# Expert stage of a routed decoder layer: 40 blocks of 128 rows in place of 24 blocks of 256

## The diff under test

The block has 128 rows (`SW`), and there are 40 blocks, which is again enough for any routing. `up` still runs 48 matmuls for a block, each with 128 moving columns instead of 256; `down` runs 24 instead of 48. The hidden layer of a block fills two PSUM banks instead of four, so that two blocks have a set each (`bank[2 * p + h]`), and the gelu output `e_h` becomes two buffers. Semaphore counts follow: `up` and gelu hand over half a block at a time (four chunks of 128 columns each) and wait for the block two back instead of one back. Loads, stores, transposes and evictions have half the size, and there are 40 of each.

```diff
...
-SW = 2 * P
-ST = SW // P
+SW = P
+HB2 = IC // 2
 
 SLOT_BLOCKS = B * P * TOP // SW + E
...
-        e_h = wk[:, 0:IC * SW]
+        e_h = [wk[:, i * IC * SW:(i + 1) * IC * SW] for i in range(2)]
...
             def fload(n, half, p, old):
                 if old:
                     sp.wait_ge(f_turn, n - 1)
-                sp.dma_start(e_xb[p].rearrange("p (r w) -> p r w", r=ST),
-                             xs[bass.ts(n, SW), :].rearrange("(r p) w -> p r w", p=P)).then_inc(f_ld[p], 16)
+                sp.dma_start(e_xb[p], xs[bass.ts(n, SW), :]).then_inc(f_ld[p], 16)
...
-                sp.dma_start(ys[bass.ts(n, SW), :].rearrange("(r p) d -> p r d", p=P),
-                             e_y[p].rearrange("p (r d) -> p r d", r=ST)).then_inc(f_st[p], 16)
+                sp.dma_start(ys[bass.ts(n, SW), :], e_y[p]).then_inc(f_st[p], 16)
...
             def up(n, e, p, early):
 
                 pe.wait_ge(f_tev, n + 1)
                 for m in range(IC):
-                    if m % 2 == 0 and not early:
-                        pe.wait_ge(f_gelu, 4 * n - 3 + m // 2)
-                    dst = bank[m // 2][:, (m % 2) * SW:(m % 2 + 1) * SW]
+                    h = m // HB2
+                    if m % HB2 == 0 and not early:
+                        pe.wait_ge(f_gelu, 2 * n - 3 + h)
+                    dst = bank[2 * p + h][:, (m % HB2) * SW:(m % HB2 + 1) * SW]
                     for c in range(DC):
                         w = w1x[:, bass.ds(e * (2 * DC * I) + c * I + m * P, P)]
                         mm(dst, w, e_xT[p][:, c * SW:(c + 1) * SW], start=(c == 0), stop=False)
...
-                    if m % 2 == 1:
+                    if m % HB2 == HB2 - 1:
                         last.then_inc(f_g1, 1)
 
             def down(n, e, p, early):
 
                 if not early:
                     pe.wait_ge(f_yev, n - 1)
-                for r in range(ST):
-                    for m in range(IC):
...
+                dst = bank[4 + p][:, 0:D]
+                for m in range(IC):
+                    if m % HB2 == 0:
+                        pe.wait_ge(f_lo, 2 * n + m // HB2 + 1)
+                    w = w2x[:, bass.ds(e * (IC * 2 * D) + m * 2 * D, 2 * D)]
+                    hi, lo = e_hi[p][:, m * SW:(m + 1) * SW], e_lo[p][:, m * SW:(m + 1) * SW]
+                    mm(dst, hi, w[:, 0:D], start=(m == 0), stop=False)
+                    mm(dst, hi, w[:, D:2 * D].bitcast(F16), start=False, stop=False)
+                    last = mm(dst, lo, w[:, 0:D], start=False, stop=(m == IC - 1))
                 last.then_inc(f_g2, 1)
...
-                up(n, e_n, 1, False)
+                up(n, e_n, 1, first)
                 turn(n + 1, half, 0, False)
...
-            def fgelu(n, early):
+            def fgelu(n, p, early):
                 e = act.value_load(bexp[0:1, bass.ds(n, 1)], min_val=0, max_val=E - 1)
                 for m in range(IC):
-                    if m % 2 == 0:
-                        act.wait_ge(f_g1, 4 * n + 1 + m // 2)
-                    if m % (IC // 2) == 0 and not early:
-                        act.wait_ge(f_lo, 2 * n - 1 + m // (IC // 2))
-                    last = A(e_h[:, m * SW:(m + 1) * SW], bank[m // 2][:, (m % 2) * SW:(m % 2 + 1) * SW], ACT.Gelu,
+                    h = m // HB2
+                    if m % HB2 == 0:
+                        act.wait_ge(f_g1, 2 * n + 1 + h)
+                        if not early:
+                            act.wait_ge(f_lo, 2 * n - 3 + h)
+                    last = A(e_h[p][:, m * SW:(m + 1) * SW], bank[2 * p + h][:, (m % HB2) * SW:(m % HB2 + 1) * SW], ACT.Gelu,
                              bias=b1s[:, bass.ds(e * IC + m, 1)])
...
```

More of the change, by code:

```diff
@@ L177, in build @@
         XTf = XT[:].rearrange("p c t -> p (c t)")
-        e_h = wk[:, 0:IC * SW]
+        e_h = [wk[:, i * IC * SW:(i + 1) * IC * SW] for i in range(2)]
         e_hi = [XTf[:, i * I:(i + 1) * I].bitcast(BF16) for i in range(2)]
         e_lo = [XTf[:, (2 + i) * I:(3 + i) * I].bitcast(F16) for i in range(2)]
-        e_xb = [stg[:, i * ST * D:(i + 1) * ST * D].bitcast(BF16) for i in range(2)]
-        e_xT = [stg[:, (2 + i) * ST * D:(3 + i) * ST * D].bitcast(BF16) for i in range(2)]
-        e_y = [wk[:, IC * SW + i * ST * D:IC * SW + (i + 1) * ST * D] for i in range(2)]
+        e_xb = [stg[:, i * D:(i + 1) * D].bitcast(BF16) for i in range(2)]
+        e_xT = [stg[:, (2 + i) * D:(3 + i) * D].bitcast(BF16) for i in range(2)]
+        e_y = [wk[:, 2 * IC * SW + i * D:2 * IC * SW + (i + 1) * D] for i in range(2)]
         RING = 8
@@ L273, in _ @@
             sp.wait_ge(r_zero, 1)
-            sp.dma_start(xs.rearrange("(n p) w -> p n w", p=P), zrow.unsqueeze(1).broadcast_to([P, SB * ST, 2 * D])).then_inc(r_zero, 16)
+            sp.dma_start(xs.rearrange("(n p) w -> p n w", p=P), zrow.unsqueeze(1).broadcast_to([P, SB, 2 * D])).then_inc(r_zero, 16)
             def load_context(b):
@@ L757, in turn @@
                     for c in range(DC):
-                        for r in range(ST):
-                            last = nc.tensor.transpose(
-                                bank[6][:].bitcast(dt)[:, ((part * DC + c) * ST + r) * P:((part * DC + c) * ST + r + 1) * P],
-                                e_xb[p].bitcast(dt)[:, (r * 2 + part) * D + c * P:(r * 2 + part) * D + (c + 1) * P], one[:])
+                        k = part * DC + c
+                        last = nc.tensor.transpose(bank[6][:].bitcast(dt)[:, k * P:(k + 1) * P],
+                                                   e_xb[p].bitcast(dt)[:, k * P:(k + 1) * P], one[:])
                 last.then_inc(f_turn, 1)
@@ L1037, in _ @@
             A(caT, bank[7][:], ACT.Copy).then_inc(r_caTev, 1)
-            def fgelu(n, early):
+            def fgelu(n, p, early):
                 e = act.value_load(bexp[0:1, bass.ds(n, 1)], min_val=0, max_val=E - 1)
                 for m in range(IC):
-                    if m % 2 == 0:
-                        act.wait_ge(f_g1, 4 * n + 1 + m // 2)
-                    if m % (IC // 2) == 0 and not early:
-                        act.wait_ge(f_lo, 2 * n - 1 + m // (IC // 2))
-                    last = A(e_h[:, m * SW:(m + 1) * SW], bank[m // 2][:, (m % 2) * SW:(m % 2 + 1) * SW], ACT.Gelu,
+                    h = m // HB2
[4 more added lines that the diff above has]
+                    last = A(e_h[p][:, m * SW:(m + 1) * SW], bank[2 * p + h][:, (m % HB2) * SW:(m % HB2 + 1) * SW], ACT.Gelu,
                              bias=b1s[:, bass.ds(e * IC + m, 1)])
-                    if m % 2 == 1:
+                    if m % HB2 == HB2 - 1:
                         last.then_inc(f_gelu, 1)
             act.wait_ge(r_meta, 1)
-            fgelu(0, True)
-            with act.Fori(1, SB) as n:
-                fgelu(n, False)
+            fgelu(0, 0, True)
+            fgelu(1, 1, True)
+            with act.Fori(1, SB // 2) as i:
+                fgelu(2 * i, 0, False)
+                fgelu(2 * i + 1, 1, False)
             for q in range(len(LN_AFTER)):
@@ L1415, in xTev @@
                 dve.wait_ge(f_turn, n + 1)
-                V.tensor_copy(e_xT[p].bitcast(U16), bank[6][:].bitcast(U16)).then_inc(f_tev, 1)
+                V.tensor_copy(e_xT[p].bitcast(U16), bank[6][:].bitcast(U16)[:, 0:2 * DC * P]).then_inc(f_tev, 1)
             def split(n, p, early):
@@ L1421, in split @@
                 for h in range(2):
-                    dve.wait_ge(f_gelu, 4 * n + 2 * h + 2)
+                    dve.wait_ge(f_gelu, 2 * n + h + 1)
                     if not early:
@@ L1425, in split @@
                     sl = slice(h * half, (h + 1) * half)
-                    V.tensor_copy(e_hi[p][:, sl], e_h[:, sl]).then_inc(f_hi, 1)
+                    V.tensor_copy(e_hi[p][:, sl], e_h[p][:, sl]).then_inc(f_hi, 1)
                     dve.wait_ge(f_hi, 2 * n + h + 1)
-                    V.tensor_tensor(out=e_lo[p][:, sl], in0=e_h[:, sl], in1=e_hi[p][:, sl], op=ALU.subtract).then_inc(f_lo, 1)
+                    V.tensor_tensor(out=e_lo[p][:, sl], in0=e_h[p][:, sl], in1=e_hi[p][:, sl], op=ALU.subtract).then_inc(f_lo, 1)
             def yev(n, half, p, early):
@@ L1433, in yev @@
                     dve.wait_ge(f_st[p], 16 * half)
-                V.tensor_copy(e_y[p], bank[4 + p][:]).then_inc(f_yev, 1)
+                V.tensor_copy(e_y[p], bank[4 + p][:, 0:D]).then_inc(f_yev, 1)
             def fstep(n, half, p):
```

## The computation

```python
logits = _gelu(x @ rw1) @ rw2
probs = jax.nn.softmax(logits, axis=-1)
wgt, idx = jax.lax.top_k(probs, TOP_K)          # TOP_K = 2
for e in range(E):                              # E = 8
    Ye = _gelu(x @ w1[e] + b1[e]) @ w2[e] + b2[e]
    Ce = _gelu(b1[e]) @ w2[e] + b2[e]
    for k in range(TOP_K):
        mask = idx[..., k] == e
        active = jnp.any(mask).astype(x.dtype)
        term = jnp.where(mask[..., None], Ye, Ce)
        out = out + active * wgt[..., k:k + 1] * term
x = _layernorm(x + out, axis=-1)
```

## Where the time went without the edit

| | before |
|---|---|
| time, median of 3 runs | 725.09 us (723.5 to 725.15) |
| span of the profiled execution | 723.4 us |
| TensorE matmul busy | 576.9 us, 80% of the span |
| TensorE weight load busy | 475.0 us, 66% |
| VectorE busy | 388.8 us, 54% |
| ScalarE busy | 272.7 us, 38% |
| chain that ended last, share of TensorE | 73% |

### Profiler output for the unedited kernel

How to read it: one execution, slowest core, us unless ns; L and a number is a source line. 1 busy time by engine, 2 the same in 40 slices (tenths; PEclk the granted TensorE clock), 3 DMA queues, 4 the chain that set the end, 5 groups by cost and what they waited for, 6 DMA issues and landing times.

```text
span 723.4 us, 15965 instructions
## 1 busy us (share of the span) xinstructions
PE 576.9 (80%) x5566; PEld 475.0 (66%) x5567; DVE 388.8 (54%) x772; ACT 272.7 (38%) x555; POOL 175.6 (24%) x166
## 2 busy tenths in 40 slices
PE   4757789999999999963002899999999999997440
PEld 4636467777777877752002688989989989986110
DVE  0163845888888888855400345345445345342664
ACT  0011634676777767762000332322322322321022
POOL 1900212244352443510673000000000000000773
PEclk9976575999999999975555899999999999999555
DMA  8910021113122131200233010111111111100343
GB/s 288 356 45 0 1 92 61 62 63 122 60 91 89 60 119 60 89 1 0 73 108 96 15 47 29 58 58 43 58 38 35 58 58 43 58 29 30 108 135 115
DMA packets 41710, 53.36 MB, mean 74 GB/s; under 512 B 3920, under 2 KB 36848, under 8 KB 41424
## 3 DMA queue, kind: packets, MB, share of 16 engines
q1 hardware_dynamic: 38272, 42.33, 17.9%
q0 software_dynamic: 3120, 8.52, 3.7%
q10 hardware_dynamic: 288, 2.10, 0.8%
HBM read 34.06 MB, written 18.87 MB: 73 GB/s over the span
## 4 chain that ended last, share of the span: by engine, by line
PE 73%; DVE 8%; POOL 8%; issue 5%; DMA 3%; ACT 2%; POOLq 0%; ACTq 0%; SPq 0%; DVEq 0%
PE bank L773 6%; PE bank L774 6%; PE bank L777 6%; PE bank L793 6%; PE bank L795 6%; PE bank L794 6%; POOL x_by_slot L419 4%; PE bank L617 4%; POOL work L435 3%; PE bank L603 3%; PE bank L613 3%; PE bank L598 2%; PE bank L605 2%; PE bank L604 2%; PE bank L666 2%
## 5 line engine op out<-in xcount | busy, mean ns | idle before, releaser
L1047 ACT ACTIVATE work<-bank,b1s 128x256 f32<-128x256 f32 x192 | 80.2, 470 | 175.9 <-PE bank L777 175.9
L793 PE MATMUL bank<-w_hi_bf_lo_f,XT 128*128 x384 | 104.7, 273 | 0.0
L794 PE MATMUL bank<-w_hi_bf_lo_f,XT 128*128 x384 | 104.7, 273 | 0.0
L795 PE MATMUL bank<-w_hi_bf_lo_f,XT 128*128 x384 | 104.7, 273 | 0.0
L773 PE MATMUL bank<-stage,w_hi_bf_lo_f 128*128 128x256 bf16 x384 | 96.8, 278 | 4.2 <-DVE stage L1416 4.2
L1416 DVE COPY stage<-bank 128x1024 uint16<-128x1024 uint16 x24 | 16.6, 691 | 154.4 <-PE bank L759 154.4
L389 POOL TENSOR_TENSOR w_hi_bf_lo_f<-stage,w_hi_bf_lo_f 128x1024 f32 (+1 forms) x32 | 68.2, 2131 | 128.3 <-ACT w_hi_bf_lo_f L961 128.3
L774 PE MATMUL bank<-stage,w_hi_bf_lo_f 128*128 128x256 f16 x384 | 96.7, 278 | 0.0
L777 PE MATMUL bank<-stage,w_hi_bf_lo_f 128*128 128x256 bf16 x384 | 74.8, 277 | 0.0
L424 POOL DMA_INDIRECT XT<-y_by_slot,zidx x1 | 1.0, 984 | 279.7 <-DMA y_by_slot<-work 279.7
L1428 DVE TENSOR_TENSOR XT<-work,XT 128x1024 f16<-128x1024 f32 x48 | 58.8, 1225 | 1.7
(11 more groups left out here) (247 smaller groups left out, 1359.3 us busy)
## 6 DMA issues: line engine op xcount, KB each, us to landing
stage<-in_w SPq DMA_DIRECT2D x32, 512.0 KB, 3.4
x_by_slot<-w_hi_bf_lo_f SPq DMA_DIRECT2D x1, 6144.0 KB, 22.6
stage<-x_by_slot SPq DMA_DIRECT2D x24, 256.0 KB, 2.8
y_by_slot<-work SPq DMA_DIRECT2D x24, 256.0 KB, 2.2
XT<-in_xT ACTq DMA_DIRECT2D x2, 1024.0 KB, 6.4
X<-in_x SPq DMA_DIRECT2D x1, 2048.0 KB, 11.6
out_x<-X SPq DMA_DIRECT2D x16, 128.0 KB, 1.7
w_hi_bf_lo_f<-in_wqx SPq DMA_DIRECT2D x1, 512.0 KB, 7.6
```

Of the source, the lines that this page charges most:

```text
L793: mm(dst, hi, w[:, 0:D], start=(m == 0), stop=False)
L794: mm(dst, hi, w[:, D:2 * D].bitcast(F16), start=False, stop=False)
L795: last = mm(dst, lo, w[:, 0:D], start=False, stop=(m == IC - 1))
L1047: last = A(e_h[:, m * SW:(m + 1) * SW], bank[m // 2][:, (m % 2) * SW:(m % 2 + 1) * SW], ACT.Gelu, bias=b1s[:, bass.ds(e * IC + m, 1)])
```

## Forecast, written ahead of the run

The prediction took TensorE to bound the expert stage. From 725 us it took 40 us for the new blocks, added 10 us of load stall and took off 3 us at the first and last block: 692 us, range 680 to 718.

## Measured

The edit cost 5.1% of the run time.

The changed kernel takes 760.51 us (median; 759.88 to 760.72) against 724.3 us before, measured beside it: ratio 1.0509, 95% interval 1.0464 to 1.0554. It is 5% slower; 692 us were forecast, with a range up to 718.

What follows compares the result with a forecast made beforehand.

Steps and rivals of the forecast that it cites:

- load stall: Expert stage, every second block's load: issued after the previous output eviction and store, about 0.5 us for 20 pairs, 10 us back.
- the pace of the narrow up matmuls: Up phase: 48 matmuls of 128 columns at the transposes' 0.056 us take 2.70 us, a block 5.55 us.
- The strongest way to slower: Up matmuls with register addresses miss the transposes' pace: gain gone at 0.077 us, about 769 us at 0.10; slower: chance 0.11.
- TensorE sets the stage's pace: Expert stage: TensorE is busy 40.00 of 40 us at granted clock 1.00.
- 128 rows need 24 down matmuls at 0.109 us: Down phase of a new block: 24 matmuls, still 256 columns wide, take 2.62 us.
- VectorE and ScalarE have room: Expert stage: VectorE works 17.23 us and ScalarE 12.58 us of 40 us, and both keep room after the change.
- 5120 rows instead of 6144: Expert stage: 40 blocks of 128 rows replace 24 of 256; 222 us against 262 us, 40 us less.

## Review

### Why the prediction was wrong

**The main cause.** The first layer's weights are read at addresses that TensorE forms in a register from the expert's index, one register instruction for each of 32 addresses in a block. The changed kernel's trace shows new addresses 0.12 us apart, whether one matmul or two use them; 32 of them take about 4 us. With 256 rows a block the 48 up matmuls took 48 x 0.109 = 5.2 us and hid this. With 128 rows they would take 48 x 0.056 = 2.7 us, and hide it no longer: the up phase takes 4.2 us, and 4.26 us with the step to the transposes. The change halves the matmuls' width but not the number of addresses in a block, and 40 blocks have 1280 of them where 24 had 768. With these addresses fixed, and all else of the change kept, the kernel took 709.4 us instead of 760.5: faster than before (ratio 0.9822, interval 0.9783 to 0.9861) where the change made it slower (1.0509, interval 1.0464 to 1.0554).

The forecast's sum closes with three terms put right: 692 us, less the 10 us of load stall that did not occur, plus 40 x (4.26 - 2.70) = 62 us of up phase, plus 40 x 0.43 = 17 us of a gap before each up phase (below) give 761 us; 760.5 were measured.

**The step that failed: the pace of the narrow up matmuls.** The prediction took 0.056 us from the transposes, which also have 128 columns and a weight load each, and said "if". The pace is right for the array: with fixed addresses the up matmuls keep 0.056 us, and the old kernel with each up matmul cut into two of 128 columns keeps it too (727.6 against 723.6 us). But the transposes read fixed addresses, so their rows could not vouch for a stream with a register instruction between the matmuls. None of the rows that the forecast was made from shows such an instruction. The old trace does hold them: during its up phases their start times lie 0.124 us apart (median) too, ahead of the matmuls, so that nothing waited for them. Thirty-two of these, 4 us, against the forecast up phase of 2.7 us would have told that the step fails.

The Trainium skill, in "TensorE: Matmul & The Clock Gate", section "Back-to-back issue gap", gives about 81 ns a matmul as the sustained pace of pairs of weight load and matmul with 128 columns. The changed kernel's mean of 4.2 / 48 = 0.088 us looks like that rule at work, but it is not: 0.056 us is held over 48 such pairs once the addresses are fixed, so here the measurement decides against the figure. The same page's section "Wait — 56ns, not 53.3ns?" gives 55.6 ns for back-to-back matmuls of 128 columns, and the trace agrees with 0.056 us.

**The strongest way to slower was named and underrated.** It was this one, with a chance of 0.11: up matmuls whose weights sit at an address from a register don't keep the pace. Its threshold (the gain is gone at 0.077 us each) fits the measured mean of 0.088 us in a slower kernel, and at 0.10 us it gave a block of 7.65 us; 7.58 us was measured. That this is so close is luck: it put 4.8 us on the up phase, where 4.2 to 4.3 us were measured, and nothing on the gap before it. And it tied the price to the matmul and its weight load; the runs show a price of the instruction. An added register instruction that no matmul depends on cost 0.10 us where the matmuls did not hide it (883.1 us with 32 more of them in a block, the clock's part included), and taking half of the address instructions away brought nearly all of the gain back (714.4 us), since the rest ran beside the matmuls.

**The gap before each up phase was not forecast.** From the start of the last down matmul to that of the first up matmul 0.54 us pass on average instead of 0.11. With the second layer's addresses fixed too and the loads of the expert's index gone, the gap vanished and the kernel took 703.7 us, 5.7 us less than with the up addresses alone fixed. So this too is work of TensorE's own stream. In every second block the changed kernel's trace shows in this gap the end of the load of the expert's index and then register instructions about 0.1 us apart up to the first weight load; in the other blocks it shows the branch of the loop and register instructions. With the up addresses alone fixed the gap stayed, at 0.46 us, only where the index is loaded. How much of it the second layer's addresses cause was not tried by themselves.

**The load wait was too small, and in the changed kernel it does not show.** The forecast put 0.5 us on every second block. In the changed kernel the long up phase covers the load; with the up addresses fixed the wait is 1.14 us. The forecast counted the output eviction (0.4 us) and the landing, but not the time until the load is issued: in that run the eviction ends at 471.91 and SyncE, which first issues the store and ends a turn of its loop, issues the load at 473.18, 1.27 us later. With 2.1 us to land, 0.4 + 1.3 + 2.1 us stand against an up phase of 2.7 us, which leaves 1.1 us.

**What held.** TensorE sets the stage's pace; 128 rows need 24 down matmuls at 0.109 us (2.6 us); VectorE and ScalarE have room; 5120 rows instead of 6144. With the register work taken away the kernel does get faster, by 2 to 3%, and its 703.7 us lie within the range that was forecast; the load wait there (1.16 us on average, some 23 us in 20 pairs instead of 10) is about what parts them from 692. Why one register instruction takes 0.10 us of the stream was not tried.

### What to carry to other kernels

Count the instructions of an engine's stream that no profile row shows as busy, above all the register instructions that form addresses, and set them against the time of the work that they precede: at 0.12 us each, four addresses are hidden by six matmuls of 256 columns (0.65 us) but not by six of 128 (0.34 us). A pace read from one group of instructions holds for another only if what stands between the instructions is the same too. Before work is cut into smaller pieces, ask what stays once per piece.

### What the runs showed of the hardware

TensorE's granted clock fell while its busy share stayed at 98 to 99%. In the run with one more register instruction for each address, the windows view (busy us of each engine, then the granted clock) shows:

```profile
500.00:540.00 40.00, 39.43 (x281) 24.12 (x280) 9.80 (x21) 9.13 (x32) 0.00 (x0) 0.80 0.09 26
700.00:740.00 40.00, 39.52 (x286) 24.09 (x284) 11.11 (x23) 8.36 (x30) 0.00 (x0) 0.84 0.08 26
```

A mean of 0.80 mixes the two levels. Right after an up phase whose last chunks took 0.90 us for six matmuls, down matmuls start 0.21 us apart, half the full pace, and later in the same down phase 0.11 us apart again:

```profile
528.12 0.42 PE L795 MATMUL bank<-w_hi_bf_lo_f,XT 128*128 x1
528.34 0.42 PE L796 MATMUL bank<-w_hi_bf_lo_f,XT 128*128 x1
...
530.94 0.27 PE L794 MATMUL bank<-w_hi_bf_lo_f,XT 128*128 x1
531.05 0.27 PE L795 MATMUL bank<-w_hi_bf_lo_f,XT 128*128 x1
```

The busy share counts the modelled length of a matmul (0.22 us) and not its 0.056 us in the stream, so a sparse stream looks full. In the changed kernel, at 0.49 us for six matmuls, the clock stayed at 1.00.
